# Eight-core gated attention and 4-bit FFN: operands loaded already turned, x centred and added on VectorE, one accumulating pass for the softmax bias

## Chip, cores and metric

One Trainium2 chip (trn2), all 8 cores; each core computes one of 8 batch rows and they exchange nothing. The metric is the device time in microseconds (us) of the slowest core, median over executions.

## What is computed

Per core x and ctx are 128 x 512 in f32; `_layernorm` has no affine part and an eps of 1e-5. As the reference has it (the axes are the reference's, `einsum` as written):

```python
# attention; key = value = ctx, query = _layernorm(x), KC = 128
sim = jnp.einsum('ncs,nds->ncd', key, query) * KC ** (-0.5)
sim = jax.nn.softmax(sim, axis=1)
context = jnp.einsum('ncd,nds->ncs', sim, value)
x = x + jnp.tanh(g_xattn[0]) * context
# 4-bit FFN, 512 -> 1376 -> 512, W = scales[g_idx] * (nibble - (zero + 1))
h = jax.nn.silu(xf @ Wg) * (xf @ Wu)              # xf = _layernorm(x)
x = x + jnp.tanh(g_ffn[0]) * (h @ Wd)
```

## The kernel before, in words

Every engine has one queue of its own, written out by hand, in which instructions run in order; semaphores tie the queues together. There is no planner. The 512 columns of x and ctx are reordered on the host.

Front part (attention). SyncE loads, in this order, `ctx_order`, `x_order`, `tables` (constants, indices, scales), `words[0]`, `z_words`, `words[1]`, `words[2]`, `down_words` (L255 to L262). TensorE first runs 14 matmuls on a zeroed tile (`keep_busy`, L746), which keep it busy while the loads are under way. It then transposes ctx (L806), spreads the negated row sums of ctx over all partitions with one f32 matmul (L809) and transposes x (L812). An f32 matmul is recorded as two MATMUL instructions with two weight loads. ScalarE copies the spread sums (L621) and the transposed x (L624) out of PSUM. VectorE makes `ctxT` centred and scaled by 512 (L509). Four f32 matmuls give the scores (L820, 8 instructions). VectorE takes the negated maximum of the scores (L523) and multiplies it with `score_scale` (L526), which GpSimd makes from the variance (L286, L289). ScalarE runs exp with that bias (L632), VectorE the reciprocal and the final scaling of `probs` (L529, L532).

x centred, `x_c`, is made on ScalarE (L626), transposed into the PSUM bank of `x2T` by f32 matmuls against the identity (L825), and the attention output is accumulated on top (L840): `x2T` is then x centred plus attention, turned. ScalarE copies its first half (L637), VectorE its second (L536). The same output in row order goes to `x2_ps` (L844) and is added to x by VectorE (L544).

ScalarE's queue in this part is L621, L624 twice, L626, the tanh of the two gates `tanhs` (L628), `tanh_x` (L630), exp (L632), then copies. GpSimd's is the identity, two clears, `ctx_c` (L282), `veps1`, `score_scale`, then the copies of scales into `to_turn` (L296, L298), which `turn_tables` (L798) transposes. VectorE's `scale_part` (L405) makes the parts of the scales.

Weights part. Scales are expanded by `gather` matmuls (L691, L695, four at a time into a ring of four PSUM banks); `weight(n)` on VectorE (L433) forms a tile of weights from unpacked bytes (`unpack`, L411) and the gathered scale; GpSimd forms others (L351). TensorE runs 24 jobs `project(j)` (L716, L721), with the gathers placed behind jobs 1, 4, 8 and so on. A gather waits until the tiles of the gather four places before it are formed (`w_formed`). Then the hidden values are formed and turned, and 11 tiles of the down projection run in two halves (L771). `out` is stored in two halves.

## Time and profile before

| what | value |
|---|---|
| median of the runs shown | 54.05 us (3 runs, 54.03 to 55.46) |
| the profiled execution, its own time | 54.09 us |
| its span, first to last instruction, slowest core (6) | 52.6 us |
| spans of cores 0 to 7 | 51.9, 52.0, 52.5, 52.3, 52.3, 52.5, 52.6, 52.5 us |
| busy over the span of core 6: PE, DVE, ACT, POOL | 47.4, 33.7, 23.8, 26.4 us |

The span leaves out 1.5 us of the execution's own time that lies around it. PE is TensorE's matmuls, PEld its weight loads, DVE VectorE, ACT ScalarE, POOL GpSimd, SP SyncE. L12 is line 12 of the kernel before. An operation's row in the timeline gives its start, its length (of several instructions together where it says xN), and in brackets the idle time before it and what ended that. Ends of matmuls are modelled.

### The profile page before, as it was taken

Reading aid. Unit: us, or ns where it says so; the run is one execution under the profiler, and the core shown is the slowest. Engines: PE = TensorE matmul, PEld = TensorE weight load, DVE = VectorE, ACT = ScalarE, POOL = GpSimd, SP = SyncE. Lnnn points to the kernel's source line nnn. Section 1 sums busy time; section 2 is a strip of 40 time slices with the busy share of each in tenths; the row PEclk is TensorE's granted clock in tenths of the full one; section 3 lists DMA queues with packets and bytes.
Section 4 is the critical chain, followed back from the end, with each engine's and each line's share of the span. In section 5 each row is a group of like instructions: output and inputs, shape, how many; then the busy total and the mean of one; then the engine's idle time right before and its main releaser. Section 6 shows DMA issues by size and latency. Waiting matters only on the chain.

```text
span 52.6 us, 970 instructions; the slowest of 8 cores (51.9 to 52.6 us)
## 1 busy us (share of the span) xinstructions
PE 47.4 (90%) x229; PEld 27.4 (52%) x229; DVE 33.7 (64%) x70; ACT 23.8 (45%) x47; POOL 26.4 (50%) x54
## 2 busy tenths in 40 slices
PE   0799978999999999999999999999999999999800
PEld 0579956773555653323332524416478888885500
DVE  0108198578979959799679798997997300134430
ACT  0900266666006391298989999953162040000000
POOL 3796219177797000003799999999997000000000
PEclk9999999999999999999999999999999999999999
DMA  0399699989510000000000000000000000000022
GB/s 0 26 351 172 108 290 356 315 231 330 224 37 0 0 0 0 0 0 0 12 0 0 0 0 0 0 0 0 0 0 0 0 12 0 0 0 0 0 100 100
DMA packets 1445, 3.50 MB, mean 67 GB/s; under 512 B 160, under 2 KB 672, under 8 KB 1312
## 3 DMA queue, kind: packets, MB, share of 16 engines
q1 hardware_dynamic: 1296, 3.31, 22.8%
q10 hardware_dynamic: 144, 0.13, 0.7%
q8 instruction: 2, 0.03, 0.2%
q14 instruction: 3, 0.02, 0.1%
HBM read 3.18 MB, written 0.26 MB: 66 GB/s over the span
## 4 chain that ended last, share of the span: by engine, by line
PE 87%; DVE 3%; issue 2%; ACT 2%; DVEq 0%; ACTq 0%
PE psum L721 34%; PE psum L771 19%; PE psum L746 6%; PE psum L716 5%; PE psum L695 4%; PE psum L753 3%; PE psum L840 2%; PE psum L825 2%; PE psum L844 2%; PE psum L691 2%; PE psum L798 2%; PE psum L806 2%; ACT x_c L626 1%; PE psum L788 1%; DVE ctxT L509 1%
## 5 line engine op out<-in xcount | busy, mean ns | idle before, releaser
L721 PE MATMUL psum<-w_gu,x2T 128*128 128x512 f32 (+1 forms) x40 | 18.9, 588 | 0.0
L771 PE MATMUL psum<-w_down,hiddenT 128*128 128x256 f32 (+1 forms) x44 | 10.4, 385 | 0.0
L721 PEld LDWEIGHTS psum<-w_gu,x2T 128*128 128x128 f32 x40 | 6.7, 189 | 7.0 <-issue 6.2
L433 DVE SCALAR_TENSOR_TENSOR w_gu<-words,psum 128x352 f32<-128x352 uint8 (+1 forms) x16 | 8.8, 599 | 1.6 <-PE psum L695 1.4
L351 POOL TENSOR_TENSOR w_gu<-late_words,w_gu 128x512 f32<-128x512 bf16 x8 | 9.8, 1262 | 0.0
L771 PEld LDWEIGHTS psum<-w_down,hiddenT 128*128 128x128 f32 x44 | 8.0, 189 | 1.5 <-issue 0.2
L594 ACT ACTIVATE w_gu<-psum 128x512 f32<-128x512 f32 x8 | 4.3, 595 | 3.8 <-PE psum L695 3.8
L604 ACT ACTIVATE late_words<-words 128x512 bf16<-128x512 uint8 x8 | 4.6, 644 | 0.0
L746 PE MATMUL psum<-warm 128*128 128x256 bf16 x14 | 3.1, 418 | 1.6 <-DVE warm L500 1.6
L433 DVE SCALAR_TENSOR_TENSOR w_down<-down_words,psum 128x512 f32<-128x512 uint8 x7 | 4.4, 684 | 0.2 <-DVE down_words L411 0.2
L351 POOL TENSOR_TENSOR w_down<-late_words,w_down 128x512 f32<-128x512 bf16 x4 | 4.4, 1125 | 0.0
L339 POOL TENSOR_SCALAR small<-moments 128x1 f32<-128x1 f32 x1 | 0.2, 235 | 7.5 <-DVE moments L366 7.5
L617 ACT ACTIVATE hiddenT<-psum 128x512 f32<-128x512 f32 (+1 forms) x3 | 1.7, 562 | 4.6 <-PE psum L753 4.6
L474 DVE COPY down_sums<-psum 128x60 f32<-128x60 f32 x1 | 0.2, 220 | 4.7 <-PE psum L771 4.7
L746 PEld LDWEIGHTS psum<-warm 128*128 128x128 bf16 x14 | 2.0, 145 | 2.3 <-issue 1.6
L716 PE MATMUL psum<-w_gu,x2T 128*128 128x360 f32 x8 | 3.1, 473 | 0.0
L411 DVE TENSOR_SCALAR down_words<-down_words,tables 128x512 int32<-128x512 int32 (+1 forms) x3 | 3.1, 1045 | 0.0
L589 ACT ACTIVATE table<-psum 128x512 bf16<-128x512 bf16 x3 | 1.8, 594 | 2.8 <-PE psum L798 2.8
L462 DVE SCALAR_TENSOR_TENSOR hidden<-gated,small,psum 128x512 f32<-128x512 f32 x2 | 2.3, 1146 | 0.6 <-DVE gated L444 0.6
L612 ACT ACTIVATE tanh_g<-psum,small 128x512 f32<-128x512 f32 (+1 forms) x3 | 2.0, 661 | 1.3 <-PE psum L721 1.3
L695 PE MATMUL psum<-table,pick_gu 32*128 32x512 bf16 (+1 forms) x24 | 2.5, 361 | 0.0
L695 PEld LDWEIGHTS psum<-table,pick_gu 32*128 32x128 bf16 x24 | 0.6, 91 | 3.4 <-issue 3.3
(109 smaller groups left out, 66.3 us busy)
## 6 DMA issues: line engine op xcount, KB each, us to landing
words<-words_in SPq DMA_DIRECT2D x2, 512.0 KB, 9.0
down_words<-down_in SPq DMA_DIRECT2D x1, 1024.0 KB, 11.4
words<-words_in SPq DMA_DIRECT2D x1, 352.0 KB, 6.1
ctx_order<-ctx_order_in SPq DMA_DIRECT2D x1, 256.0 KB, 2.9
x_order<-x_order_in SPq DMA_DIRECT2D x1, 256.0 KB, 3.2
tables<-tables_in SPq DMA_DIRECT2D x1, 132.0 KB, 3.0
out<-y SPq DMA_DIRECT2D x1, 128.0 KB, 1.8
out<-y ACTq DMA_DIRECT2D x1, 128.0 KB, 1.8
```

Of the source, the lines that this page charges most:

```text
L351: pool.tensor_tensor(tile, late_words[:, n, :], tile, ALU.mult).then_inc(late_formed, 1)
L411: dve.tensor_scalar(tile, tile, ints[:, shift:shift + 1], ints[:, I_NIBBLES:I_NIBBLES + 1], ALU.logical_shift_right, ALU.bitwise_and).then ...
L433: dve.scalar_tensor_tensor(out=tile, in0=source.bitcast(U8).rearrange("p (n t) -> p n t", t=4)[:, :, byte], scalar=-CENTRE, in1=scale, op0 ...
L462: dve.scalar_tensor_tensor(out=hidden[:, FIRST_DOWN[c]:FIRST_DOWN[c] + KT, :].rearrange("p t (h r) -> p t h r", h=2), in0=gate.rearrange(o ...
L594: act.activation(to, gather_bank(gather_of(c, gu, t)), ACT.Copy).then_inc(scales_copied, 1)
L604: act.activation(late_words[:, late_of(c, gu, t), :], source.bitcast(U8).rearrange("p (n t) -> p n t", t=4)[:, :, byte], ACT.Copy, bias=-C ...
L612: act.activation(tanh_g[:, c % 2, 0:WIDTH[c]], psum[:, acc_bank(c, 0), 0:WIDTH[c]], ACT.Tanh, scale=tanh_scale).then_inc(tanh_made, 1)
L695: pe.matmul(gather_bank(n)[:, 0:WIDTH[c]], pick_gu[rows, t, :], table[rows, slot, 0:WIDTH[c]], start=True, stop=True, tile_position=(rows. ...
L716: mm = pe.matmul(psum[:, acc_bank(c, gu), 0:SHORT + 2 * GI], x2T[:, t, :], w_gu[c][:, gu, t, :], start=(t == 0), stop=(t == KT - 1), skip_ ...
L721: mm = pe.matmul(psum[:, acc_bank(c, gu), 0:WIDTH[c]], x2T[:, t, :], w_gu[c][:, gu, t, 0:WIDTH[c]], start=(t == 0), stop=(c > 0 and t == K ...
L746: pe.matmul(psum[:, 4, 0:2 * P], warm[:, 0:P], warm[:, :], start=True, stop=True)
L771: mm = pe.matmul(down_ps[half], hiddenT[:, i, :], w_down[:, i, columns], start=(i == 0), stop=(i == DT - 1), skip_group_check=True)
```

## The change

The host also hands over x turned (`xT_in`) and ctx turned, the latter in two halves (`ctxT0_in`, `ctxT1_in`): 512 KB more to load. The loads run in the order x_order, xT, ctxT0, ctxT1, tables, ctx_order, z_words, words[0], words[1], words[2], down_words. The eight transposes, the copies of their results and the sum of ctx on VectorE go. TensorE spreads the mean of x with one f32 matmul; VectorE subtracts it from xT in two halves (`xT_c`); the scores are `xT_c` by plain `ctxT`. The row sums of ctx come from four f32 matmuls with one moving column of ones behind the scores, and ScalarE copies them negated ahead of the tanh of the gates. The softmax bias is made by one pass over the scores with the negated scale and an accumulated minimum, where GpSimd makes the negated scale. GpSimd takes over the two `scale_part` steps, and its `ctx_c` now stands behind them. x centred no longer goes through TensorE: VectorE adds `xT_c` to the attention output in both halves. The table of slot 0 is turned behind the attention output instead of ahead of it; the attention output in row order is made in two halves, the second behind job 0; `x2` is formed ahead of weights 4 to 7; `form_hidden(0)` is moved ahead of an unpacking. The first busy matmuls are 17 instead of 14, on constants, and 2 and 4 more of them fill places behind the spread of the mean and behind the sums of ctx.

```diff
-WARM_UP = 14
+WARM_UP = 17
+FILL = (2, 4)
...
+    xT_in = dram("xT_in", [P, KT, P], F32)
+    ctxT_in = [dram(f"ctxT{half}_in", [P, 2, P], F32) for half in range(2)]
...
+            sp.dma_start(x_order[:, :], x_order_in).then_inc(x_order_loaded, 16)
+            sp.dma_start(xT[:, :, :], xT_in).then_inc(xT_loaded, 16)
+            sp.dma_start(ctxT[:, 0:2, :], ctxT_in[0]).then_inc(ctxT0_loaded, 16)
+            sp.dma_start(ctxT[:, 2:4, :], ctxT_in[1]).then_inc(ctxT1_loaded, 16)
+            sp.dma_start(tables[:, 0:C_COLS + I_COLS + S_COLS], tables_in).then_inc(tables_loaded, 16)
             sp.dma_start(ctx_order[:, :], ctx_order_in).then_inc(ctx_order_loaded, 16)
-            sp.dma_start(x_order[:, :], x_order_in).then_inc(x_order_loaded, 16)
-            sp.dma_start(tables[:, 0:C_COLS + I_COLS + S_COLS], tables_in).then_inc(tables_loaded, 16)
+            sp.dma_start(z_words[:, :], zeros_in).then_inc(zeros_loaded, 16)
             sp.dma_start(words[0][:, :, :], words_in[0]).then_inc(words_loaded[0], 16)
-            sp.dma_start(z_words[:, :], zeros_in).then_inc(zeros_loaded, 16)
             for c in range(1, 3):
                 sp.dma_start(words[c][:, :, :], words_in[c]).then_inc(words_loaded[c], 16)
...
-            pool.wait_ge(stats_made, 1)
-            pool.tensor_scalar(ctx_c[:, :], ctx_order[:, :], float(D), ctx_sum, ALU.mult, ALU.add).then_inc(ctx_centred, 1)
-
-
             pool.wait_ge(moments_made, 1)
-            pool.tensor_scalar(veps1, moments[:, 1, 1:2], EPS, float(P * D * D), ALU.add, ALU.mult).then_inc(pool_ln1, 1)
+            pool.tensor_scalar(veps1, moments[:, 0, 1:2], EPS, float(P), ALU.add, ALU.mult).then_inc(pool_ln1, 1)
             pool.wait_ge(pool_ln1, 1)
             pool.wait_ge(half_pow_made, 1)
             pool.tensor_tensor(score_scale, veps1, half_pow, ALU.pow).then_inc(pool_ln1, 1)
+            pool.wait_ge(pool_ln1, 2)
+            pool.tensor_scalar(neg_scale, score_scale, -1.0, 0.0, ALU.mult, ALU.add).then_inc(pool_ln1, 1)
+
...
+            pool.wait_ge(tables_loaded, 16)
+            for n in range(1, PARTS):
+                if n > 1:
+                    pool.wait_ge(parts_made, n - 1)
+                pool.tensor_tensor(scale_parts[:, n, :], scale_parts[:, n - 1, :], high_half(scale_parts[:, n - 1, :]), ALU.subtract).then_inc(parts_made, 1)
+
+
+            pool.wait_ge(ctx_order_loaded, 16)
+            pool.wait_ge(ctx_sum_copied, 1)
+            pool.tensor_scalar(ctx_c[:, :], ctx_order[:, :], float(D), ctx_sum, ALU.mult, ALU.add).then_inc(ctx_centred, 1)
...
-            dve.memset(warm[:, :], 0.0).then_inc(warm_made, 1)
-
-            dve.wait_ge(ctx_order_loaded, 16)
-            dve.tensor_reduce(ctx_sum, ctx_order[:, :], AX_X, ALU.add, negate=True).then_inc(stats_made, 1)
             dve.wait_ge(x_order_loaded, 16)
-            dve.bn_stats(stats[:, 1, :], x_order[:, :]).then_inc(stats_made, 1)
-            dve.wait_ge(ctx_turned, 1)
-            dve.wait_ge(spread_copied, 1)
+            ln_stats(0, x_order[:, :])
+            dve.wait_ge(means_spread, 1)
+            dve.wait_ge(xT_loaded, 16)
             for half in range(2):
-                dve.scalar_tensor_tensor(out=ctxT[:, 2 * half:2 * half + 2, :], in0=ctxT_ps[:, half * 2 * P:(half + 1) * 2 * P].rearrange("p (t m) -> p t m", t=2),
-                                         scalar=float(D), in1=neg_sums[:, :].unsqueeze(1).broadcast_to([P, 2, P]),
-                                         op0=ALU.mult, op1=ALU.add).then_inc(ctxT_copied, 1)
-            dve.wait_ge(stats_made, 2)
-            dve.bn_aggr(moments[:, 1, :], stats[:, 1, :]).then_inc(moments_made, 1)
-            dve.wait_ge(moments_made, 1)
-            dve.tensor_scalar(neg_mean, moments[:, 1, 0:1], -1.0, None, ALU.mult).then_inc(neg_mean_made, 1)
-            group_step(0)
-            scale_part(1)
-            group_step(1)
-            scale_part(2)
-            group_step(2)
+                dve.tensor_tensor(xT_c[:, 2 * half:2 * half + 2, :], xT[:, 2 * half:2 * half + 2, :],
+                                  means_ps.unsqueeze(1).broadcast_to([P, 2, P]), ALU.subtract).then_inc(x_centred, 1)
+            for n in range(3):
+                group_step(n)
 
             dve.wait_ge(scored, 1)
-            dve.tensor_reduce(neg_max, score_ps, AX_X, ALU.max, negate=True).then_inc(max_made, 1)
-            dve.wait_ge(max_made, 1)
-            dve.wait_ge(pool_ln1, 2)
-            dve.tensor_tensor(exp_bias, neg_max, score_scale, ALU.mult).then_inc(bias_made, 1)
+            dve.wait_ge(pool_ln1, 3)
+            dve.tensor_scalar(neg_scores[:, :], score_ps, neg_scale, None, ALU.mult, ALU.min, accum_out=exp_bias).then_inc(bias_made, 1)
             one_hots()
             dve.wait_ge(exp_made, 1)
             dve.reciprocal(exp_inv, exp_sum).then_inc(inv_made, 1)
...
             dve.tensor_scalar(probs[:, :], probs[:, :], exp_inv, tanh_x, ALU.mult, ALU.mult).then_inc(probs_made, 1)
             unpack_zeros()
             unpack(flat(words[0]), words_loaded[0])
-            dve.wait_ge(x2T_made, 1)
-            dve.tensor_copy(x2T[:, 2:4, :], x2T_ps[1].rearrange("p (t m) -> p t m", t=2)).then_inc(x2T_copied, 1)
-            for n in range(4):
+            for half in range(2):
+                dve.wait_ge(x2T_made, half + 1)
+                dve.tensor_tensor(x2T[:, 2 * half:2 * half + 2, :], x2T_ps[half].rearrange("p (t m) -> p t m", t=2),
+                                  xT_c[:, 2 * half:2 * half + 2, :], ALU.add).then_inc(x2T_copied, 1)
+            for n in range(2):
                 weight(n)
             down_one_hots()
-            for n in range(4, 8):
+            for n in range(2, 4):
                 weight(n)
-
-            dve.wait_ge(valued, 1)
+            dve.wait_ge(valued, 2)
             dve.scalar_tensor_tensor(out=x2[:, :].rearrange("p (r t h) -> p t h r", t=KT, h=2), in0=x2_ps.rearrange("p (t h r) -> p t h r", t=KT, h=2),
                                      scalar=float(D), in1=x_order[:, :].rearrange("p (t h r) -> p t h r", t=KT, h=2),
                                      op0=ALU.mult, op1=ALU.add).then_inc(x2_made, 1)
+            for n in range(4, 8):
+                weight(n)
...
                 weight(n)
+            form_hidden(0)
             unpack(flat(down_words[:, 2:4, :]), down_loaded)
-            form_hidden(0)
...
-            act.wait_ge(sums_spread, 1)
-            act.activation(neg_sums[:, :], neg_sums_ps, ACT.Copy).then_inc(spread_copied, 1)
-            for half in range(2):
-                act.wait_ge(x_turned, half + 1)
-                act.activation(xT[:, 2 * half:2 * half + 2, :], xT_ps[half].rearrange("p (t m) -> p t m", t=2), ACT.Copy).then_inc(xT_copied, 1)
-            act.wait_ge(neg_mean_made, 1)
-            act.activation(x_c[:, :], x_order[:, :], ACT.Identity, bias=neg_mean).then_inc(x_centred, 1)
+            act.wait_ge(ctx_summed, 1)
+            act.activation(ctx_sum, ctx_sum_ps, ACT.Copy, scale=-1.0).then_inc(ctx_sum_copied, 1)
...
-            act.wait_ge(x2T_made, 1)
-            act.activation(x2T[:, 0:2, :], x2T_ps[0].rearrange("p (t m) -> p t m", t=2), ACT.Copy).then_inc(x2T_copied, 1)
...
-                    pe.matmul(psum[:, 4, 0:2 * P], warm[:, 0:P], warm[:, :], start=True, stop=True)
+                    pe.matmul(psum[:, 4, 0:2 * P], nc.const_aps.tensor(1.0, [P, P], BF16), nc.const_aps.tensor(1.0, [P, 2 * P], BF16), start=True, stop=True)
...
-            pe.wait_ge(warm_made, 1)
             keep_busy(WARM_UP)
             pe.wait_ge(ident_made, 2)
-            pe.wait_ge(ctx_order_loaded, 16)
+            pe.wait_ge(moments_made, 1)
+            pe.matmul(means_ps, moments[:, 0, 0:1].broadcast_to([P, P]), ident[:, :], start=True, stop=True).then_inc(means_spread, 1)
+            keep_busy(FILL[0])
+
             for t in range(KT):
-                mm = pe.transpose(ctxT_ps[:, t * P:(t + 1) * P], ctx_order[:, t * P:(t + 1) * P], ident[:, :])
-            mm.then_inc(ctx_turned, 1)
-            pe.wait_ge(stats_made, 1)
-            pe.matmul(neg_sums_ps, ctx_sum.broadcast_to([P, P]), ident[:, :], start=True, stop=True).then_inc(sums_spread, 1)
-            pe.wait_ge(x_order_loaded, 16)
+                if t == 0:
+                    pe.wait_ge(ctxT0_loaded, 16)
+                    pe.wait_ge(x_centred, 1)
+                if t == 2:
...
+            mm.then_inc(scored, 1)
             for t in range(KT):
-                mm = pe.transpose(xT_ps[t // 2][:, t % 2 * P:(t % 2 + 1) * P], x_order[:, t * P:(t + 1) * P], ident[:, :])
-                if t % 2 == 1:
-                    mm.then_inc(x_turned, 1)
-
-            for t in range(KT):
-                if t % 2 == 0:
-                    pe.wait_ge(xT_copied, t // 2 + 1)
-                    pe.wait_ge(ctxT_copied, t // 2 + 1)
-                mm = pe.matmul(score_ps, xT[:, t, :], ctxT[:, t, :], start=(t == 0), stop=(t == KT - 1))
-            mm.then_inc(scored, 1)
-
-            pe.wait_ge(x_centred, 1)
-            for t in range(KT):
-                pe.matmul(x2T_ps[t // 2][:, t % 2 * P:(t % 2 + 1) * P], x_c[:, t * P:(t + 1) * P], ident[:, :], start=(t % 2 == 0), stop=False,
-                          skip_group_check=True)
+                mm = pe.matmul(ctx_sum_ps, ctxT[:, t, :], nc.const_aps.tensor(1.0, [P, 1], F32), start=(t == 0), stop=(t == KT - 1))
+            mm.then_inc(ctx_summed, 1)
+            keep_busy(FILL[1])
+
             pe.wait_ge(ident_b_made, 1)
             pe.wait_ge(hot_made, 1)
             for t in range(KT):
                                       hot_gu[:, t, :, :].rearrange("p m r -> p (m r)"), ident_b[:, :])
             mm.then_inc(hot_turned, 1)
             turn_tables((1,))
-            pe.wait_ge(exp_made, 1)
-            turn_tables((0,))
             pe.wait_ge(ctx_centred, 1)
             pe.wait_ge(probs_made, 1)
             for t in range(KT):
-                mm = pe.matmul(x2T_ps[t // 2][:, t % 2 * P:(t % 2 + 1) * P], ctx_c[:, t * P:(t + 1) * P], probs[:, :], start=False, stop=True,
-                               skip_group_check=True)
-            mm.then_inc(x2T_made, 1)
+                mm = pe.matmul(x2T_ps[t // 2][:, t % 2 * P:(t % 2 + 1) * P], ctx_c[:, t * P:(t + 1) * P], probs[:, :], start=True, stop=True)
+                if t % 2 == 1:
+                    mm.then_inc(x2T_made, 1)
+            turn_tables((0,))
             gather(0, RING)
-            pe.matmul(x2_ps, probs[:, :], ctx_order[:, :], start=True, stop=True).then_inc(valued, 1)
+
+            def residual(half):
+
+                pe.matmul(x2_ps[:, half * HALF:(half + 1) * HALF], probs[:, :], ctx_order[:, half * HALF:(half + 1) * HALF],
+                          start=True, stop=True).then_inc(valued, 1)
+
+            residual(0)
             pe.wait_ge(x2T_copied, 2)
 
             for j in range(GU_JOBS):
                 project(j)
+                if j == 0:
+                    residual(1)
                 if j == 7:
                     turn_sums()
-                if j in GATHERS_BEHIND:
-                    first = RING * (GATHERS_BEHIND.index(j) + 1)
-                    gather(first, min(first + RING, len(picked)))
                 if j == 1:
                     pe.wait_ge(hot_down_made, 1)
                     pe.wait_ge(table_copied[0], 1)
                     for c in range(3):
                         pe.transpose(pick_down_ps[:, c * P:(c + 1) * P], hot_down[:, KT * c:KT * c + KT, :].rearrange("p t r -> p (t r)"), ident_b[:, :])
                     turn_tables((2,))
+                if j in GATHERS_BEHIND:
+                    first = RING * (GATHERS_BEHIND.index(j) + 1)
+                    gather(first, min(first + RING, len(picked)))
                 if j == 4:
                     turn_zero_table()
                 if j == 12:
     for c, (lo, hi) in enumerate(CHUNKS):
         shared[f"words{c}_in"] = np.concatenate([gu[:, :, lo:hi]] * 2)
```

## Rows read from the trace of the kernel before

**Rows 1.** The page: clock granted in 40 slices, and shares of the chain that ended last.

```profile
PEclk9999999999999999999999999999999999999999
...
PE 87%; DVE 3%; issue 2%; ACT 2%; DVEq 0%; ACTq 0%
```

**Rows 2.** The chain in order of time, core 6: start us, length us, what.

```profile
1.60 3.15 PE psum L746 x14
...
10.12 0.55 PE psum L798 x8
...
10.80 1.13 PE psum L840 x8
...
12.34 1.05 PE psum L844 x2
...
17.43 0.33 PE psum L695 x4
```

**Rows 3.** Timeline of core 6, first 11 us: start us, length us, engine, operation.

```profile
1.95 0.42 SPq L257 DMA_DIRECT2D tables<-tables_in  x1
...
4.03 0.69 DVE L503 TENSOR_REDUCE small<-ctx_order 128x1 f32<-128x512 f32 x1 [2.57 <-DMA ctx_order<-ctx_order_in]
...
4.77 0.69 DVE L505 BATCH_NORM_STATS2 stats<-x_order 128x6 f32<-128x512 f32 x1
4.91 0.69 POOL L282 TENSOR_SCALAR ctx_c<-ctx_order,small 128x512 f32<-128x512 f32 x1 [0.49 <-DVE small L503]
...
6.51 0.76 DVE L509 SCALAR_TENSOR_TENSOR ctxT<-psum,neg_sums 128x256 f32<-128x256 f32 x2 [1.05 <-ACT neg_sums L621]
...
7.19 0.17 DVE L513 BATCH_NORM_AGGREGATE moments<-stats 128x2 f32<-128x6 f32 x1
7.19 1.13 PE L820 MATMUL psum<-ctxT,xT 128*128 128x128 f32 x8 [0.35 <-DVE ctxT L509]
...
8.34 0.19 ACT L628 ACTIVATE tanhs<-tables 128x2 f32<-128x2 f32 x1
8.43 0.29 DVE L523 TENSOR_REDUCE small<-psum 128x1 f32<-128x128 f32 x1
...
...
8.62 0.20 ACT L630 ACTIVATE small<-tanhs 128x1 f32<-128x1 f32 x1
...
9.32 0.46 ACT L632 ACTIVATE probs<-psum,small 128x128 f32<-128x128 f32 x1 [0.50 <-DVE small L526]
...
10.31 0.35 DVE L532 TENSOR_SCALAR probs<-probs,small 128x128 f32<-128x128 f32 x1 [0.18 <-DVE small L529]
```

**Rows 4.** Timeline of core 0, the spread of the sums.

```profile
5.06 0.30 PEld L809 LDWEIGHTS psum<-ident,small 128*128 128x128 f32 x2
...
5.65 0.28 ACT L621 ACTIVATE neg_sums<-psum 128x128 f32<-128x128 f32 x1 [2.91 <-PE psum L809]
```

**Rows 5.** Timeline of core 2, first load landed and scores.

```profile
4.25 0.69 DVE L503 TENSOR_REDUCE small<-ctx_order 128x1 f32<-128x512 f32 x1 [2.79 <-DMA ctx_order<-ctx_order_in]
...
7.19 1.23 PE L820 MATMUL psum<-ctxT,xT 128*128 128x128 f32 x8 [0.30 <-DVE ctxT L509]
```

**Rows 6.** Timeline of core 5, first load landed and exp.

```profile
4.96 0.69 DVE L503 TENSOR_REDUCE small<-ctx_order 128x1 f32<-128x512 f32 x1 [3.50 <-DMA ctx_order<-ctx_order_in]
...
9.30 0.46 ACT L632 ACTIVATE probs<-psum,small 128x128 f32<-128x128 f32 x1 [0.26 <-DVE small L526]
```

**Rows 7.** DMA issues of core 3: KB each, us from issue to landing.

```profile
tables<-tables_in SPq DMA_DIRECT2D x1, 132.0 KB, 5.5
```

**Rows 8.** DMA issues of core 6.

```profile
words<-words_in SPq DMA_DIRECT2D x1, 352.0 KB, 6.1
```

**Rows 9.** Timeline of core 6, weights on VectorE.

```profile
12.38 1.80 DVE L433 SCALAR_TENSOR_TENSOR w_gu<-words,psum 128x352 f32<-128x352 uint8 x4
...
14.95 1.81 DVE L433 SCALAR_TENSOR_TENSOR w_gu<-words,psum 128x352 f32<-128x352 uint8 x4 [0.29 <-PE psum L695]
...
16.68 1.07 DVE L544 SCALAR_TENSOR_TENSOR x<-psum,x_order 128x512 f32<-128x512 f32 x1
```

More of the change, by code:

```diff
@@ L152, in build_program @@
         ctx_c = sb("ctx_c", [P, D], F32)
-        ctxT, xT, x2T = (sb(n, [P, KT, P], F32) for n in ("ctxT", "xT", "x2T"))
-        probs = sb("probs", [P, P], F32)
+        ctxT, xT, xT_c, x2T = (sb(n, [P, KT, P], F32) for n in ("ctxT", "xT", "xT_c", "x2T"))
+        neg_scores, probs = sb("neg_scores", [P, P], F32), sb("probs", [P, P], F32)
         x2 = sb("x2", [P, D], F32)
-        stats = sb("stats", [P, 3, 6], F32)
-        moments = sb("moments", [P, 3, 2], F32)
+        stats = sb("stats", [P, 2, 6], F32)
+        moments = sb("moments", [P, 2, 2], F32)
         small = sb("small", [P, 16], F32)
@@ L170, in build_program @@
         y = sb("y", [P, D], F32)
-        half_pow, veps1, _, score_scale, neg_max, exp_bias, exp_sum, exp_inv, veps2, rstd2, tanh_scale, h_scale, neg_mean, ctx_sum, tanh_x = (
+        half_pow, veps1, neg_scale, score_scale, _, exp_bias, exp_sum, exp_inv, veps2, rstd2, tanh_scale, h_scale, _, ctx_sum, tanh_x = (
             small[:, n:n + 1] for n in range(15))
@@ L555, in _ @@
             dve.wait_ge(x2_made, 1)
-            ln_stats(2, x2[:, :])
+            ln_stats(1, x2[:, :])
             sum_split(1)
@@ L973, with turned @@
     order = rows_of(np.arange(D)).T.reshape(-1)
-    ins = [{"x_order_in": np.ascontiguousarray(x[b][:, order]),
-            "ctx_order_in": np.ascontiguousarray(ctx[b][:, order]), **shared} for b in range(CORES)]
+    def turned(rows):
+        return np.ascontiguousarray(rows[:, order].T.reshape(KT, P, P).transpose(1, 0, 2))
+    ins = [{"x_order_in": np.ascontiguousarray(x[b][:, order]), "ctx_order_in": np.ascontiguousarray(ctx[b][:, order]),
+            "xT_in": turned(x[b]), **{f"ctxT{half}_in": np.ascontiguousarray(turned(ctx[b])[:, 2 * half:2 * half + 2]) for half in range(2)},
+            **shared} for b in range(CORES)]
     r = run_bass_kernel_spmd(build_program(), ins, core_ids=list(range(CORES)))
```

32 lines of the change are left out of this document (12 added, 20 removed).

## The prediction

> **What bounds the kernel now.** I read the page first, then the chain in order of time, then the timelines of several cores. TensorE holds 87% of the chain [rows 1]. In order of time the chain leaves TensorE only ahead of the attention output; from its start at 10.80 us on [rows 2] pieces of TensorE follow one another to the end. So the time is S, the start of the attention output matmuls (L840), plus TensorE's work behind it. S is 1.48 us behind the start of exp (9.32 on core 6, exp, reciprocal, scaling of `probs` and a hand-over of 0.14) [rows 2, 3]. The change can pay by making exp start earlier or by taking work out behind S.
>
> The cores differ in front of exp. The first load is in use at 4.03, 4.25 and 4.96 us on cores 6, 2 and 5 [rows 3, 5, 6]. The clock row reads 9 throughout [rows 1], yet the 14 first matmuls of 256 columns take 3.15 us, 0.22 each, so 1.2 GHz [rows 2]. The eight score instructions take 1.13 us on core 6 and 1.23 on core 2 [rows 3, 5]: there the first still ran at the low level. TensorE had been busy since 1.60 with hardly a pause, and cores reach the full level at different times up to 7.3 us.
>
> **The change, in front of exp.** I count from L, the first VectorE row: 4.03, 4.25 or 4.96. The first load is now x_order, as large as ctx_order was, so L stays.
>
> - Statistics: 0.69 + 0.12 hand-over + 0.17 [rows 3]: L+0.98.
> - Spread of the mean, idle TensorE: hand-over 0.11, then 0.59 from weight load to consumer [rows 4]. At 1.2 GHz its two instructions cost 0.09 more each, 0.77. L+1.68 or L+1.86. The 17 first matmuls take 17 x 0.22 = 3.7 us and begin up to 0.4 earlier, as they no longer wait for VectorE; they end at about 4.9, ahead of the spread.
> - Centring xT: two halves as L509, 0.42 and 0.35 behind [rows 3]. The first is ready at L+2.10 or L+2.28. xT, second in the queue, and the halves of ctxT behind it are in by then: x_order was in use at 4.77, 0.74 behind ctx_order's 256 KB [rows 3]; 256 KB more make 5.5, against 6.4.
> - Scores: 0.14 + 1.13 [rows 3]: L+3.37 or L+3.55, plus 0.1 for every instruction at 1.2 GHz (the difference of rows 3 and 5). The transposes, four copies and two centrings that led to 8.32 are gone.
> - Bias: 0.89 from L523 to exp now (8.43 to 9.32) [rows 3]. The single pass with an accumulated result is not in the trace: between 0.29 (L523 alone) and 0.69 (both steps of now, 0.89 less two hand-overs); I take 0.35, next to the one-pass row, plus two hand-overs of 0.1. It would allow exp 0.55 behind the scores.
> - But exp is not next. ScalarE's queue now has `ctx_sum`, `tanhs`, `tanh_x` ahead of exp, and `ctx_sum` waits for eight further TensorE instructions behind the scores. They have one moving column but load 128 x 128 f32 weights each. No row shows one. Nearest above is the score instruction, 0.12 apart, 1.0 for eight; nearest below are two weight loads in 0.30 on core 0, some 0.11 apart [rows 4], 0.9. A floor that leaves out the loads, 0.2, is the other end. I take 0.9. Then 0.1 to ScalarE, and the copy, tanhs and tanh_x: 8.34 to 8.82 is 0.48 for the last two [rows 3], with a copy of 0.1 net 0.57. Exp starts 1.57 behind the scores, where the bias would have allowed 0.55: VectorE's saving of 0.3 to 0.5 is hidden.
>
> The Trainium skill, in "TensorE: Matmul & The Clock Gate", section "Wait — 56ns, not 53.3ns?", says that start-to-start can fall to about 25 ns when the moving side is small. By it eight such instructions cost 0.2 us, and exp would start 0.7 earlier than in my sum.
>
> Exp thus starts at L+4.94 with a fast TensorE, at L+5.12 with a slow one plus 0.1 for each slow score instruction.
> Core 6: 4.03 + 5.12 + 0.25 = 9.40, +0.08 against 9.32. Core 2, whose rows behind 7.19 are those of core 6, with three slow instructions: 4.25 + 5.12 + 0.3 = 9.67, +0.35. Core 5, fast but landed late: 4.96 + 4.94 = 9.90 against 9.30 [rows 6], +0.60. Before, TensorE's slow transposes covered a late load; now every tenth of lateness is in the path. The bounds of these terms together are -0.7 and +0.9.
>
> **Other work between the scores and S.** GpSimd's `ctx_c` (0.69 [rows 3]) now starts when ScalarE has copied the sums, 9.1 to 9.5, and ends by 10.2; two short copies (an estimate of 0.4, as half as much as `ctx_c`) release slot 1's table at 10.3 to 10.6, and its four transposes take half of 0.55, 0.28 [rows 2]. S is at 10.9 or later, so this just fits; without that cover it costs what it is late, at most 0.3. The four filling matmuls (0.11 each at full level) and the one-hot transposes lie inside the wait for `probs`. Dropping L825 (8 instructions, 1.13 as L820) gives nothing: it lay beside the softmax. Scale parts move to GpSimd's idle time. Cost zero each.
>
> **Loads.** words[0] landed 6.1 us behind its issue at 2.42 [rows 3, 8], 8.5; now 576 KB more are ahead of it, an estimate of 1.7 us at 0.74 per 256 KB: 10.2, needed at 10.7, when `probs` is made (10.31 + 0.35 [rows 3]). Covered by 0.5; beyond that VectorE's queue, the additions to x2T with it, slips one for one. tables took 5.5 us on core 3 [rows 7], from 1.95 [rows 3] to 7.5; two issues and 256 KB later it is 8.4. VectorE's index steps stand ahead of the bias pass and need 0.6: bias at 9.4, exp at 9.5. That core has room (52.3 us); on another it adds up to 0.3.
>
> **Behind S.** Four transposes of slot 0 move from ahead of S to behind the attention output: half of 0.55, +0.27 [rows 2]. The residual's L844 is 1.05 for two instructions [rows 2]; halved it costs the same columns and two more weight loads that are hidden, between 0 and 0.15; I take 0.01. The halves of x2T (0.42 and 0.42 now both on VectorE) end at S+1.66, while TensorE does transposes, gather (0.40) and half the residual until S+2.33. Weight 0 starts when the gather's first result is there, S+1.77, and is formed at S+2.3. Covered. VectorE then needs 12.38 to 17.75 less the wait of 0.29, 5.1 us, for eight weights, the one-hots and x2 [rows 9]; in the new order weight 7 is formed at S+6.8, and the gather that waits for it is reached at 17.43 - 10.80 + 0.27 = S+6.9 [rows 2]. Between 0 and 0.1 of wait; I take 0. x2 one microsecond earlier and `form_hidden(0)` earlier release things that TensorE does not wait for: 0. Sum behind S: +0.28.
>
> **Sum.** Core 6 +0.36, core 2 +0.63, core 5 +0.88: spans of 52.96, 53.13 and 53.38, so the slowest core is 0.5 (if no load is as late as core 5's) to 0.8 above 52.6. I take +0.65: 54.09 + 0.65 = 54.7. The median shown is 0.04 below the profiled execution, which changes nothing.
>
> **Rivals.**
> 1. The sums of ctx are short (0.2 instead of 0.9). Exp starts 0.7 earlier and the gain of the shorter front shows: 54.7 - 0.7 = 54.0, and with the full clock ahead of the scores on every core 53.7. For it: one moving column. Against it: the spacing of f32 weight loads [rows 4].
> 2. TensorE stays low. It was busy from 1.60 without a gap ahead of every rise; now it idles from 4.9 to 5.1 (5.9 on a core like 5), and again ahead of the scores. If one core is still at 1.2 GHz at S: eight scores and eight attention instructions 0.1 more each, eight sums 0.11, 2.5 in all, of which 0.45 is counted; 56.1 to 56.9, about 56.5. It decides from 8 us on: a rise by then costs nothing beyond the sum. For it: rows 2 and 5 show how late a rise comes; against it: the earlier start and the fillers.
> 3. A late load. tables or words[0] 0.6 later than estimated on the slowest core: 54.7 + 0.6 = 55.3.
>
> **How the numbers follow.** Forecast (54.2 to 55.2) 0.60, rival 1 0.17, rival 2 0.11, rival 3 0.12. The likeliest is 54.7. The range takes in rival 1 whole and most of rival 3, 53.6 to 55.7, and leaves out rival 2 and a little on either side. Two per cent, about what a measurement of this kernel can tell from no change, is 1.1 us: faster (below 53.0) 0.05, only if rival 1 comes with shorter hand-overs; slower (above 55.1) 0.11 from rival 2 and 0.07 from rival 3 and the upper end, 0.18; within 0.77.
>
> **What would show it.** Right: exp behind tanh_x on ScalarE with the bias made 0.9 us before; one-column instructions 0.11 apart; exp at 9.3 to 9.9; S at least 10.8; TensorE without gap behind it. Wrong: exp near 8.6 (rival 1), score instructions 0.2 apart on the slowest core (rival 2), VectorE waiting for a load (rival 3), or TensorE waiting for a weight in jobs 0 to 5.

## The result and the profile after

The changed kernel takes 59.22 us (median of 4 runs, 59.10 to 60.72) against 54.14 for the kernel before on the same chip: ratio 1.093, 95% interval 1.087 to 1.099. Forecast: 54.7, in 53.6 to 55.7. The execution in the profile took 60.72 us, 1.5 more than the other three, so its rows are read for their durations and order and its slowest core isn't taken for the median.

The spans of the cores, 51.9 to 52.6 us before, are now far apart (span and mean granted clock of each core):

```profile
core 0: 59.2 us, clock 1.000
core 1: 54.3 us, clock 0.996
core 2: 55.8 us, clock 0.969
core 3: 53.6 us, clock 1.000
...
core 6: 57.6 us, clock 1.000
core 7: 54.1 us, clock 1.000
```

Core 3 shows what the change costs with TensorE at its full level (2.4 GHz), core 0 what comes on top. The page answers to [rows 1]: clock granted, and shares of the chain that ended last (core 0).

```profile
PEclk9999999999999999999999999999999999999999
...
PE 66%; DVE 14%; issue 7%; DMA 5%; ACT 2%; POOL 1%; DVEq 1%; ACTq 0%; POOLq 0%
```

TensorE holds 66% of the chain where it held 87%. The clock row says 9 throughout, on the core where every early matmul has the length of 1.2 GHz. On core 4, which had risen early (its 17 first matmuls took 3.37 us where core 0 took 3.78), the same row does show 1.2 GHz, from 7 to 14 us:

```profile
PEclk9999955555999999999999999999999999999999
```

So here this row shows a level that is lost again, and not one that is yet to be reached; that can be read from durations alone. By the durations cores 1, 3, 5 and 7 are at full level from the scores on, cores 0 and 6 come up only at about 20 and 17 us, and cores 2 and 4 were up and fell, core 2 from about 12 to 15 us. The timeline of core 0 (start us, length us, engine, operation, cause of the wait) answers to [rows 2 to 5]:

```profile
1.10 3.78 PE L731 MATMUL psum<-const-bfloat16-1.0 128*128 128x256 bf16 x17 [1.10 <-PEq L108]
...
4.39 0.69 DVE L376 BATCH_NORM_STATS2 stats<-x_order 128x6 f32<-128x512 f32 x1 [4.39 <-DMA x_order<-x_order_in]
...
5.51 0.77 PE L789 MATMUL psum<-ident,moments 128*128 128x128 f32 x2 [0.63 <-DVE moments L378]
...
7.37 2.05 PE L799 MATMUL psum<-ctxT,xT_c 128*128 128x128 f32 x8 [0.66 <-DVE xT_c L508]
7.93 0.18 DVE L385 SCALAR_TENSOR_TENSOR index<-tables 128x20 f32<-128x20 int32 x1 [0.73 <-DMA tables<-tables_in]
...
9.21 1.71 PE L802 MATMUL psum<-const-float32-1.0,ctxT 128*128 128x1 f32 x8
...
11.50 0.44 ACT L619 ACTIVATE probs<-psum,small 128x128 f32<-128x128 f32 x1
...
13.04 2.04 PE L817 MATMUL psum<-probs,ctx_c 128*128 128x128 f32 x8
...
18.35 1.06 PE L825 MATMUL psum<-ctx_order,probs 128*128 128x256 f32 x2
...
19.21 1.07 PE L706 MATMUL psum<-w_gu,x2T 128*128 128x352 f32 x2
```

The scores take 2.05 us for eight (1.13 at full level), the attention output 2.04 (1.13 [rows 2]), and two residual instructions still 1.06 at 18.35, 0.59 on a fast core. S is 13.04, 2.2 later than the 10.80 of [rows 2]. The same rows of core 3:

```profile
6.25 1.13 PE L799 MATMUL psum<-ctxT,xT_c 128*128 128x128 f32 x8 [0.70 <-DVE xT_c L508]
...
7.22 0.95 PE L802 MATMUL psum<-const-float32-1.0,ctxT 128*128 128x1 f32 x8
...
7.78 0.35 DVE L515 TENSOR_SCALAR_CACHE_REDUCE neg_scores<-psum,small 128x128 f32<-128x128 f32 x1
...
8.65 0.20 ACT L617 ACTIVATE small<-tanhs 128x1 f32<-128x1 f32 x1
8.76 0.44 ACT L619 ACTIVATE probs<-psum,small 128x128 f32<-128x128 f32 x1
...
10.29 1.13 PE L817 MATMUL psum<-probs,ctx_c 128*128 128x128 f32 x8
...
35.97 0.39 PE L676 MATMUL psum<-table,pick_down 32*128 32x512 bf16 x3 [0.98 <-DVE w_down L436]
```

Here S is 0.28 earlier than before (10.57), yet the span is 1.3 longer (53.6, before 52.3). From S to the transpose of the sums it is 9.91 (before 9.37), and the last gather of the down weights waits 0.98 for VectorE: 4.15 behind the one ahead of it, before 3.10. From S to the end of the span it is 43.2 to 43.4 on the four cores at full level, before 41.7 to 41.8: about 1.55 us are lost behind S even at full level. Loads on core 3 answer to [rows 7, 8] (KB each, us from issue to landing):

```profile
words<-words_in SPq DMA_DIRECT2D x1, 352.0 KB, 5.7
...
tables<-tables_in SPq DMA_DIRECT2D x1, 132.0 KB, 4.0
```

That is 10.0 and 6.9 us of the span, 0.2 and 1.5 earlier than forecast; on other cores `tables` came up to 1.4 later than here (in use at 8.41 on core 2), and the scores waited for `ctxT` (second half at 7.46 on core 1).

### The profile page after: what moved, and what is told of

It is laid out like the page before. It is cut to its first block, busy times and chain, and to the rows that moved or that the text cites. A ratio compares the mean times of both kernels' runs of the same rounds, so it can differ in the third digit from the quotient of the medians.

```text
span 59.2 us, 965 instructions; the slowest of 8 cores (53.6 to 59.2 us)
## 1 busy us (share of the span) xinstructions
PE 52.9 (89%) x232; PEld 31.2 (53%) x232; DVE 33.7 (57%) x66; ACT 22.0 (37%) x43; POOL 27.4 (46%) x57
## 4 chain that ended last, share of the span: by engine, by line
PE 66%; DVE 14%; issue 7%; DMA 5%; ACT 2%; POOL 1%; DVEq 1%; ACTq 0%; POOLq 0%
PE psum L706 18%; PE psum L756 17%; DVE down_words L414 6%; DMA x_order<-x_order_in 5%; PE psum L701 5%; PE psum L680 4%; PE psum L799 3%; PE psum L825 3%; PE psum L817 3%; PE psum L802 3%; PE psum L738 2%; DVE w_down L436 2%; PE psum L783 2%; PE psum L789 1%; DVE xT_c L508 1%
## 5 line engine op out<-in xcount | busy, mean ns | idle before, releaser
L731 PE MATMUL psum<-const-bfloat16-1.0 128*128 128x256 bf16 x23 | 5.4, 414 | 1.1 <-PEq L108 1.1
L731 PEld LDWEIGHTS psum<-const-bfloat16-1.0 128*128 128x128 bf16 x23 | 3.3, 149 | 2.2 <-issue 1.1
L701 PE MATMUL psum<-w_gu,x2T 128*128 128x360 f32 x8 | 3.8, 564 | 0.0
L414 DVE TENSOR_SCALAR down_words<-down_words,tables 128x512 int32<-128x512 int32 (+1 forms) x3 | 3.6, 1240 | 0.0
L376 DVE BATCH_NORM_STATS2 stats<-x_order 128x6 f32<-128x512 f32 x1 | 0.7, 694 | 4.4 <-DMA x_order<-x_order_in 4.4
```

The lines of the kernel that those rows point to most:

```text
L414: dve.tensor_scalar(tile, tile, ints[:, shift:shift + 1], ints[:, I_NIBBLES:I_NIBBLES + 1], ALU.logical_shift_right, ALU.bitwise_and).then ...
L701: mm = pe.matmul(psum[:, acc_bank(c, gu), 0:SHORT + 2 * GI], x2T[:, t, :], w_gu[c][:, gu, t, :], start=(t == 0), stop=(t == KT - 1), skip_ ...
L731: pe.matmul(psum[:, 4, 0:2 * P], nc.const_aps.tensor(1.0, [P, P], BF16), nc.const_aps.tensor(1.0, [P, 2 * P], BF16), start=True, stop=True)
```

## The experiments

Each is an edit of the changed kernel (after) or of the kernel before. Ratios are to the kernel before on the same chip.

**e1: after, `form_hidden(0)` back behind the unpacking.**

```diff
-            form_hidden(0)
             unpack(flat(down_words[:, 2:4, :]), down_loaded)
+            form_hidden(0)
```

> Kernel after with form_hidden(0) put back behind the unpacking of the down words. Theory form: on every core VectorE's four down weights come 1.0 to 1.2 us earlier and the gather behind job 20 no longer waits; a core with a fast TensorE ends 1.0 us earlier (about 52.8 to 53.3 instead of 53.6 to 54.3), the slowest core also, 59.2 to about 58.1. Rival (all of the loss is TensorE's low level): within 0.3 us of the kernel after.

58.9 us (58.25 to 59.51), too scattered for a ratio. The rows do tell, here of core 3: the last gather came 3.09 behind the one ahead of it again.

```profile
34.88 0.39 PE L676 MATMUL psum<-table,pick_down 32*128 32x512 bf16 x4
37.97 0.39 PE L676 MATMUL psum<-table,pick_down 32*128 32x512 bf16 x3
```

In the time it can't be seen behind the scatter of the cores, so it is measured in e4.

**e2: after, more filling matmuls.**

```diff
-WARM_UP = 17
-FILL = (2, 4)
+WARM_UP = 20
+FILL = (6, 8)
...
+            keep_busy(4)
             turn_tables((1,))
+            keep_busy(4)
```

> Kernel after with more filling matmuls (20 ahead of the mean, 6 behind it, 8 behind the sums, 4 and 4 around the table of slot 1), so that TensorE has hardly a pause before the attention output. Theory pauses: every core is at 2.4 GHz by about 7.3 us and stays there, the slowest core comes to 54.5 to 55.5 by span, the time to about 56.3. Rival (what counts is not pauses but the one-column sums, or the constant operand of the fillers): still cores at the low level behind 10 us, time 58 or more.

57.05 us (56.81 to 57.39), 1.052 [1.045, 1.060]: 2.2 less than after. All eight spans lie in 54.5 to 55.6 and the attention output takes 1.05 or 1.06 on each. So the low level is 2.2 of the 5.1 us, or a little more, as the new fillers cost something themselves: on seven cores S is 0.34 to 0.46 behind the end of `probs`, in after 0.15 on most. What is left is seen on core 5, the slowest here:

```profile
7.99 0.68 PE L799 MATMUL psum<-ctxT,xT_c 128*128 128x128 f32 x4 [0.47 <-DMA ctxT<-ctxT_in]
...
8.70 0.18 DVE L385 SCALAR_TENSOR_TENSOR index<-tables 128x20 f32<-128x20 int32 x1 [1.67 <-DMA tables<-tables_in]
...
10.56 0.69 POOL L301 TENSOR_SCALAR ctx_c<-ctx_order,small 128x512 f32<-128x512 f32 x1 [0.84 <-DMA ctx_order<-ctx_order_in]
...
11.84 0.38 PE L783 MATMUL psum<-ident_b,to_turn 128*128 128x128 bf16 x4 [0.56 <-POOL to_turn L308]
...
12.51 1.05 PE L819 MATMUL psum<-probs,ctx_c 128*128 128x128 f32 x8
```

TensorE waits for half of `ctxT`, VectorE 1.67 for `tables`: the loads are late. What holds S here in the end is a third load: `ctx_c` waits for `ctx_order`, the two copies and slot 1's table come behind it, then four fillers, and S is 1.14 behind the end of `probs` (11.37). The prediction had allowed this chain 0.3 at most.

**e3: after, the sums of ctx with 128 moving columns instead of one.**

```diff
-                mm = pe.matmul(ctx_sum_ps, ctxT[:, t, :], nc.const_aps.tensor(1.0, [P, 1], F32), ...
+                mm = pe.matmul(ctx_sum_wide, ctxT[:, t, :], nc.const_aps.tensor(1.0, [P, P], F32), ...
```

> Kernel after with the sums of ctx made with 128 moving columns of ones instead of one (same result in each column). Theory one-column: the eight one-column instructions count as little work, so with full columns fewer cores fall back or stay low behind 8 us and the time falls by 2 us or more to about 57. Theory pauses: no change beyond 0.5 us, as the sums last 0.95 us (fast) in both.

58.28 us (57.49 to 58.46), 1.066 [1.054, 1.077]: 0.9 less than after with more work, between what the two theories said. The scores are at the low level on three cores still, wholly or in part, but the attention output takes 1.13 to 1.18 on every core. Core 7:

```profile
6.93 2.45 PE L800 MATMUL psum<-ctxT,xT_c 128*128 128x128 f32 x8 [0.32 <-DVE xT_c L509]
9.18 1.92 PE L803 MATMUL psum<-const-float32-1.0,ctxT 128*128 128x128 f32 x8
...
13.21 1.18 PE L818 MATMUL psum<-probs,ctx_c 128*128 128x128 f32 x8
```

**e4: before, with the move of `form_hidden(0)` alone** (the two lines of e1, in the changed kernel's order).

> Kernel before with form_hidden(0) alone moved ahead of the unpacking of the down words. Theory form: +1.0 to +1.1 us on every core, 54.1 to 55.2. My blind pricing: 0.

55.24 us (55.05 to 56.80), 1.018 [1.009, 1.028], and the same wait in the same place, core 3:

```profile
31.36 0.39 PE L691 MATMUL psum<-table,pick_down 32*128 32x512 bf16 x4
35.55 0.39 PE L691 MATMUL psum<-table,pick_down 32*128 32x512 bf16 x3 [1.02 <-DVE w_down L433]
```

The move costs 1.0 us by itself, in the time and from S to the end of the span (42.7 to 43.0, before 41.7 to 41.8).

**e5: before, its first matmuls on constants.**

```diff
-WARM_UP = 14
+WARM_UP = 16
...
-                    pe.matmul(psum[:, 4, 0:2 * P], warm[:, 0:P], warm[:, :], start=True, stop=True)
+                    pe.matmul(psum[:, 4, 0:2 * P], nc.const_aps.tensor(1.0, [P, P], BF16), ...
```

> Kernel before whose first matmuls work on the constant ones, as in the kernel after, begin at 1.1 us without waiting for VectorE and number 16 (so they still end when the first load is in). Theory pauses: no pause is new, so the time stays at 54.0 to 54.3 or falls a little (the clock rises up to 0.5 us earlier). Rival (the constant operand or the early start leaves TensorE low): some cores low behind 8 us, 56 or more.

54.14 us, 0.998 [0.994, 1.002]: what the first matmuls multiply, and the half microsecond by which they start earlier, are nothing.

**e6: before, a pause.** `WARM_UP` 14 becomes 8.

> Kernel before with 8 first matmuls instead of 14: TensorE stands still from about 3.4 us to 4.4 us and is otherwise as before. Theory pauses: the rise comes later on some cores, part of them still at 1.2 GHz when the scores or the attention output run; slowest core +1 to +4 us, 55 to 58. Rival (a pause of 1 us ahead of the loads does nothing): within 0.3 us of before.

55.38 us (55.07 to 55.52), 1.020 [1.012, 1.027]. The first matmuls now end at 3.47, and TensorE stands still until `ctx_order` has landed, which is 0.32 to 1.21 us, core by core. The scores took 1.59 to 2.05 on seven cores and 1.13 on core 0. Core 4, with the longest pause, and core 7, with 0.37:

```profile
4.68 1.09 PE L806 MATMUL psum<-ident,ctx_order 128*128 128x128 f32 x4 [1.21 <-DMA ctx_order<-ctx_order_in]
...
7.40 2.05 PE L820 MATMUL psum<-ctxT,xT 128*128 128x128 f32 x8 [0.30 <-DVE ctxT L509]
...
11.94 1.11 PE L840 MATMUL psum<-probs,ctx_c 128*128 128x128 f32 x8
```

```profile
3.84 1.08 PE L806 MATMUL psum<-ident,ctx_order 128*128 128x128 f32 x4 [0.37 <-DMA ctx_order<-ctx_order_in]
...
8.40 1.91 PE L825 MATMUL psum<-ident,x_c 128*128 128x128 f32 x8
```

Core 7 stayed low as long as core 4, and core 0, with a pause of 0.33, didn't stay low at all: the length of the pause does not order the cores. A rise that comes later costs 1.2 us in a kernel with nothing else changed. Six matmuls fewer and the pause that they leave are one edit here and can't be told apart.

**e8: before, with the changed order behind S alone** (slot 0 turned and the residual halved as in the change, x2 ahead of weights 4 to 7, gathers behind the table of slot 2).

```diff
-            pe.wait_ge(exp_made, 1)
-            turn_tables((0,))
...
+            turn_tables((0,))
             gather(0, RING)
-            pe.matmul(x2_ps, probs[:, :], ctx_order[:, :], start=True, stop=True).then_inc(valued, 1)
+            residual(0)
...
+                if j == 0:
+                    residual(1)
```

> Kernel before with only the order behind the scores of the kernel after: slot 0's table behind the attention output, the residual in halves, x2 ahead of weights 4 to 7, the gather behind job 1 behind the other transposes. By my sum +0.28 less what its absence ahead of the attention output gives (0.1 to 0.3); by the trace of the kernel after, where attention output to the transpose of the sums takes 9.9 to 10.0 us instead of 9.4, +0.3 to +0.55: 54.4 to 54.7.

54.81 us (54.69 to 55.22), 1.011 [1.004, 1.019]: 0.6 us, with an interval of 0.2 to 1.0. By the rows it is 0.45 to 0.5: S to the end of the span is 42.2 to 42.3 (before 41.7 to 41.8), and on core 3 from S (10.34) to the transpose of the sums (20.22) it is 9.88, nearly the 9.91 of after. Of the 0.51 more than before on that core 0.46 are there when job 2 begins (5.07 behind S, before 4.61). The four transposes hold TensorE 0.31 (11.31 to 11.62); the two halves of the residual, each to the next instruction, 0.79 and 0.44, where the whole took 0.96; the rest of the stretch gives 0.12 back. x2 holds up weights 4 to 7 only, and no row of TensorE up to the sums waits for a weight, so nothing of it is seen.

**e10: before, with the one-pass bias alone** (the negated scale on GpSimd, the rest untouched).

```diff
-            dve.tensor_reduce(neg_max, score_ps, AX_X, ALU.max, negate=True).then_inc(max_made, 1)
...
+            dve.tensor_scalar(neg_scores[:, :], score_ps, neg_scale, None, ALU.mult, ALU.min, accum_out=exp_bias).then_inc(bias_made, 1)
```

> Kernel before with only the softmax bias in one accumulating pass (the negated scale made on GpSimd). The pass takes 0.35 us and exp starts 0.2 to 0.4 us earlier, but TensorE is busy with x centred, the one-hots and the tables until 0.13 us ahead of the attention output, so at most 0.15 us comes out: 53.9 to 54.2. Rival (exp is what the attention output waits for): 53.8 or less.

54.26 us, 1.001 [0.999, 1.004]: no gain. But exp did not begin earlier either. On core 6 it began at 9.44, behind a pass that had waited for GpSimd's negated scale:

```profile
8.99 0.35 DVE L526 TENSOR_SCALAR_CACHE_REDUCE neg_scores<-psum,small 128x128 f32<-128x128 f32 x1 [0.53 <-POOL small L291]
```

The scores had ended at 8.32, as in before, where exp began at 9.32. So what an earlier exp would bring is not shown by e10; it shows that in this order the one pass makes exp no earlier.

**e9: before, with 512 KB of loads that nothing reads**, in the places of `xT` and `ctxT`.

```diff
             sp.dma_start(x_order[:, :], x_order_in).then_inc(x_order_loaded, 16)
+            sp.dma_start(xT_dead[:, :, :], xT_in).then_inc(dead_loaded, 16)
+            sp.dma_start(ctxT_dead[:, 0:2, :], ctxT_in[0]).then_inc(dead_loaded, 16)
+            sp.dma_start(ctxT_dead[:, 2:4, :], ctxT_in[1]).then_inc(dead_loaded, 16)
             sp.dma_start(tables[:, 0:C_COLS + I_COLS + S_COLS], tables_in).then_inc(tables_loaded, 16)
```

> Kernel before which also loads the 512 KB of turned x and ctx, behind x_order and ahead of tables, into tiles that nothing reads. Theory loads: tables lands at 8.2 to 8.8 instead of 5 to 7.5 on the later cores, so VectorE's index steps, ahead of the bias, wait: exp and the attention output 0.5 to 1.0 us later, 54.7 to 55.2. Rival (the loads hide behind the rest, as my blind sum had it): within 0.3 us of before.

57.22 us (57.05 to 58.74), 1.053 [1.047, 1.060]: 3.0 us for loads with no reader, beyond both expectations. Core 2, where the clock falls too:

```profile
8.35 1.13 PE L833 MATMUL psum<-ident,x_c 128*128 128x128 f32 x8 [0.37 <-ACT x_c L634]
...
9.46 0.18 DVE L381 SCALAR_TENSOR_TENSOR index<-tables 128x20 f32<-128x20 int32 x1 [2.08 <-DMA tables<-tables_in]
...
11.53 0.41 PE L839 MATMUL psum<-ident_b,hot_gu 128*64 128x128 bf16 x8 [2.06 <-DVE hot_gu L394]
12.46 2.04 PE L848 MATMUL psum<-probs,ctx_c 128*128 128x128 f32 x8
```

`tables` lands at 9.4, the index steps and the bias behind them slip with it, TensorE stands for 2.06 us, and the matmuls behind the pause have the length of 1.2 GHz (2.04 for the attention output), on a core that was at full level before it. Core 0 fell too, behind a wait of 1.68 at the same place; the six cores that waited 0.85 to 1.46 there did not. The windows of core 2 (us, busy time and count of each engine, granted clock, share of DMA, GB/s) show the fall:

```profile
8.00:10.00 2.00, 1.13 (x8) 0.97 (x8) 0.52 (x4) 0.61 (x3) 0.25 (x1) 1.00 0.89 280
...
14.00:16.00 2.00, 2.00 (x8) 0.84 (x7) 1.39 (x4) 0.87 (x2) 1.40 (x4) 0.50 0.75 258
```

This core's span is 57.2 in a profiled execution of 58.72 us. In the three shorter ones one or two cores have a mean clock of 0.969 and spans of 55.4 to 55.7; of the others all but two are at 53.3 to 54.1. Late loads thus cost about 1.5 us over the 52.6 of before, and the fall that they bring 1.5 more.

**e12: the same loads behind `down_words`.** The three added lines stand last in the queue.

> Kernel e9 with the same 512 KB of unused loads issued behind down_words instead of ahead of tables. Theory queue: what counts is what stands ahead of tables and words[0] in SyncE's queue, so the time is now within 0.3 us of before, 54.0 to 54.5, and no core has TensorE at 1.2 GHz behind 8 us. Rival (the bytes themselves slow the transfers of all cores): 55 or more.

54.27 us, 1.003 [1.001, 1.004]. One of its ten executions took 55.52, with a mean clock of 0.968 on core 3, so a fall isn't ruled out. In the profile S is 9.90 to 10.81, as before, and `tables` is in use at 7.58 on core 1:

```profile
7.58 0.18 DVE L381 SCALAR_TENSOR_TENSOR index<-tables 128x20 f32<-128x20 int32 x1
...
10.81 1.13 PE L848 MATMUL psum<-probs,ctx_c 128*128 128x128 f32 x8
```

The bytes cost 0.15 us, their place in the queue 2.9.

**e7: after, with its costs taken out**: `form_hidden(0)`, x2, weights, slot 0 and residual in the old order; wide sums; `WARM_UP` 20, `FILL` (5, 4) and three fillers ahead of S; GpSimd's `ctx_c` behind the two copies into `to_turn`; exp ahead of the copy of the sums:

```diff
-            act.wait_ge(ctx_summed, 1)
-            act.activation(ctx_sum, ctx_sum_ps, ACT.Copy, scale=-1.0).then_inc(ctx_sum_copied, 1)
...
+            act.wait_ge(ctx_summed, 1)
+            act.activation(ctx_sum, ctx_sum_ps, ACT.Copy, scale=-1.0).then_inc(ctx_sum_copied, 1)
```

> Kernel after with: form_hidden(0), the table of slot 0, the residual, x2 and the gather behind job 1 back in the order of the kernel before; tanhs, tanh_x and exp ahead of the copy of the sums of ctx on ScalarE; ctx_c behind the two copies into to_turn on GpSimd; sums with 128 columns; 20 first matmuls, 5 behind the mean, 4 behind the sums, 3 ahead of the attention output. Theory (four causes: low clock, form_hidden, order behind S, sums of ctx ahead of exp): attention output at 9.9 to 11.0 us, 41.8 us behind it, slowest span 51.9 to 52.8, time 53.4 to 54.3. Rival (the 512 KB of extra loads delay ctx_order or words[0] on the slowest core): 54.5 to 55.5, with VectorE or GpSimd waiting for a load at 10 to 12 us.

55.30 us (55.04 to 56.43), 1.017 [1.009, 1.026]. 3.9 less than after, but not below before: in the profiled execution `tables` is in use at 8.5 on core 6 and 8.8 on core 4. The new order also has a price of its own, which after pays only in part (there S is 1.53 to 1.64 behind exp): `ctx_c` now runs while VectorE scales `probs`, the scaling takes 0.57 instead of 0.35, and S is 1.73 behind exp on seven cores where it was 1.48 before.

**e11: e7 with the copy of the sums ahead of tanhs and exp again** (the lines above put back).

> Kernel e7 with the copy of the sums of ctx ahead of tanhs, tanh_x and exp on ScalarE again, as in the kernel after. Theory of my blind sum (exp waits for the sums): 0.2 to 0.6 us slower than e7 (55.3), 55.5 to 55.9. Rival (tables and ctxT land so late that the bias is as late as the sums): within 0.2 us of e7.

55.08 us (54.79 to 55.25), 1.015 [1.010, 1.021]. No slower than e7, as two things cancel. Exp begins 1.24 to 2.17 behind the first index step, in e7 1.24 or 1.25 on all cores but one, so exp does gain by passing the copy. But on seven cores S is 1.46 to 1.49 behind exp, in e7 1.73, so the gain goes with the slower scaling of `probs`.

**e13: e7 with `tables` third in the queue**, between `xT` and `ctxT`.

> Kernel e7 with tables third in the queue, ahead of the two halves of ctxT. Theory queue: on the slowest cores of e7 VectorE waited for tables, which landed at 8.5 to 8.8; it lands some 0.7 earlier, ctxT as much later, and the scores wait for ctxT instead where that is late: net 0 to 0.8 us faster than e7 (55.3), 54.5 to 55.3. Rival (the order of these loads does not matter, since the slow transfers are late wherever they stand): no change, 55.2 to 55.5.

54.81 us (54.45 to 56.78), 1.010 [1.006, 1.014]: 0.5 less than e7, though the two intervals overlap. S lies between 10.44 and 11.25. Core 0 has the latest S:

```profile
7.71 1.13 PE L796 MATMUL psum<-ctxT,xT_c 128*128 128x128 f32 x8 [1.03 <-DMA ctxT<-ctxT_in]
...
9.50 0.46 ACT L614 ACTIVATE probs<-psum,small 128x128 f32<-128x128 f32 x1 [2.77 <-DVE neg_scores L514]
...
10.29 0.69 POOL L312 TENSOR_SCALAR ctx_c<-ctx_order,small 128x512 f32<-128x512 f32 x1 [1.46 <-ACT small L616]
...
10.49 0.57 DVE L520 TENSOR_SCALAR probs<-probs,small 128x128 f32<-128x128 f32 x1 [0.18 <-DVE small L517]
...
11.25 1.01 PE L817 MATMUL psum<-probs,ctx_c 128*128 128x128 f32 x7
```

The scores wait 1.03 for `ctxT`, and `probs` (ready at 11.06) and `ctx_c` (10.98) end together. Over the cores exp begins at 8.70 to 9.50, before at 8.61 to 9.32: even with `tables` in time, loading ctx turned takes about as long here as turning it did. The later S (10.44 to 11.25, before 10.09 to 10.81) has the 0.25 of the slower scaling in it. Without that S would be 10.2 to 11.0 by an estimate from these rows, still no earlier than before; no run shows it. No version of the change that I ran beats the kernel before.

## Why the prediction was wrong

**What makes up the 5.1 us.** Behind S about 1.5, on every core: `form_hidden` 1.0 (e4) and the order behind S 0.5 (e8), together close to the 1.55 that the fast cores of after lose there. The low level is at least 2.2 (e2). What is left, about 1.4, lies ahead of S in e2: late loads and e2's own fillers. e7, with the old order behind S and more fillers, is 1.1 above before, of which 0.25 is its slower scaling. That the parts add up to 5.1 is so by construction, since the last one is what is left, and they are not independent: e9 shows late loads that bring a fall of the clock. So how the last 3.6 us divide between loads and clock holds for these kernels only.

**TensorE's level: the step that failed most.** It was rival 2, at 0.11, priced at 56.1 to 56.9 and left out of the range. Two things were wrong. The chance: I set "the earlier start and the fillers" against two new pauses. e6 shows what pauses of 0.3 to 1.2 us there do to the kernel before, e2 that more filling cures it. The sign that the prediction itself had named for this rival, score instructions 0.2 apart on the slowest core, is there. The price: I counted the scores, the sums and the attention output, with "a rise by then costs nothing beyond the sum". Core 0 was low until about 20 us, and core 4 had been high and fell (the clock row above), which I had not thought of at all: it fell at about 7 us, behind pauses of 1.06 and 0.64. Behind the attention output there are residual, jobs and gathers that also double: on core 0 it is 46.2 from S to the end of the span, on core 3 43.3. Why one core rises and another doesn't stays open. With wide sums in place of the one-column ones every core was up by the attention output (e3), but that is one profiled execution of each. The Trainium skill, "TensorE: Matmul & The Clock Gate", section "HAM oscillation — how this bites in real kernels", says that waiting for a transfer between short bursts lets the clock drop and each next burst begin slow. e9 agrees: 2.06 us of waiting on core 2, then 2.04 instead of 1.13.

**`form_hidden(0)`, costed at 0: measured 1.0.** I said that it releases things for which TensorE does not wait. True of what it releases, but it was moved ahead of an unpacking on VectorE, and the weight behind that unpacking is what the last gather of the down weights waits for. I counted the instruction by its output, not by what queues behind it.

**Order behind S, costed at 0.28: measured 0.5 by the rows, 0.6 by the time.** The four transposes were nearly right (0.31, forecast 0.27). The term that was mis-sized is the halved residual: I took 0.01 for it and 0.15 at most, and its halves hold TensorE 0.27 longer than the whole did. x2 ahead of weights 4 to 7, which I had at nothing, shows no cost in the rows.

**Loads, costed as hidden: wrong where it mattered.** On core 3 `tables` was in use at 6.99, better than my 8.4; on core 0 VectorE waited until 7.93, on core 5 of e2 until 8.70. I had both halves of `ctxT` in before the scores; on core 1 the second half of the scores waited for it until 7.46. `ctx_order`, which I did not cost, held S on the slowest core of e2. I priced late loads on one core at up to 0.3 and rival 3 at 0.6. The price was two steps further: index steps, bias and exp slip together, TensorE pauses, and its level falls. e9 (+3.0) and e12 (+0.15) tell place from bytes; of after itself no run has the loads in time and nothing else changed.

**The front held where the loads were in time.** On core 3 exp began 5.01 behind the first VectorE row (forecast 4.94), directly behind `tanh_x`, with the bias made at 8.13. On cores 1 and 5, at full level but with late `ctxT` and `tables`, it was 5.58 and 5.50. One-column sums were 0.11 to 0.12 apart, 0.95 for eight (forecast 0.9), so rival 1 was wrong. The floor of about 25 ns from start to start that the Trainium skill states ("TensorE: Matmul & The Clock Gate", section "Wait — 56ns, not 53.3ns?") is far from being reached here, where each instruction loads 128 x 128 f32 weights. The single pass took 0.35 and 0.08 for its accumulator. S came 0.28 earlier on core 3. And VectorE's saving was hidden behind the sums and `tanh_x`, as I said; what it is worth in the old order e10 doesn't tell.

**Range.** 53.6 to 55.7 took its upper end from terms of one core each. Three of them (level, `form_hidden`, late loads) had the same sign, and late loads fed the level.

## What to carry to other kernels

Before TensorE's work in front of a rise is taken away, list every pause that opens, and price the low level to the place where the full level is seen again, not to the next milestone. A load is priced by its place in the queue: the same 512 KB cost 0.15 us last and 3.0 us ahead of a table that VectorE needs. Of an instruction that is moved, ask what stood behind it and now comes later, not only who reads its result.
